# A fused token-embedding, attention and mixture-of-experts block: written-out group loops, Silu for tanh, and a re-ordered stretch

## The chip, the cores and the metric

The kernel runs on one core of a Trainium2 chip. The metric is the device time of one execution in microseconds (us); less is better. The core has five instruction streams that run side by side and meet at semaphores: TensorE (PE; its weight loads are listed as PEld), VectorE (DVE), ScalarE (ACT), GpSimd (POOL) and SyncE (SP), which here only issues DMAs.

## The reference

There are 32 sequences. Each has 25 image patches (a convolution with stride 16, plus bias and position) and 128 text tokens (rows of an embedding table, rounded to 1/1024 and clipped), so S = 153 tokens of width D = 192. One block follows:

```python
h = concat([conv_tokens, text_tokens], axis=1)
x = layernorm(h)
scores = q @ k.T / 4 + chebyshev_bias          # 12 heads of 16, per head a bias over (key - query)
h = h + softmax(scores) @ v
x = layernorm(h)
expert = lambda gw, uw, dw: silu(x @ gw) * (x @ uw) @ dw      # inner width 384
shared = expert(shared)
p = sigmoid(x @ router_w + routing_bias)       # 3 routed experts, the best 2 kept, weights p / (their sum)
h = h + shared + sum_e w_e * expert(e)
```

All of it is in float32.

## The kernel before, in words

The sequences are worked in G = 8 groups of NB = 4, so a group has 640 padded columns (COLS) and T = 5 token tiles of 128 rows: four of text (one per sequence) and one of all the images. To keep float32 accuracy on PE, operands are split in a high and a low part (w_hi, w_lo; x1t and x2t hold high and low), and one product is a run of five matmuls (`split_mm`, L846).

A group passes through these stages:
- tokens: gather (POOL), quantise (DVE), layernorm 1 (`norm`, L579 and L581, on DVE; the reciprocal root on POOL, L382), transposes by PE (`turn`, L858 and L859), high part by ACT (`high_x`, L419), low part by DVE (`split_x`, L588 and L589): x1t.
- q and k: six chunks (`qk`, L866 with L846). Each is split in three bf16 parts: high by ACT (`high_qk`, L440), the rest and the middle by DVE (`split_qk`, L597 and L600), low by POOL (`low_parts`, L388). Then 24 DMAs on SP's queue (`exchange`, L270) shuffle the parts into q_stack and k_stack.
- query scores: 12 steps s (one sequence and four heads each) in which PE forms scores by query (L899, L902) and DVE takes the row maxima (`maxima`, L612 and L615). The negated maxima are turned and put into the stacks.
- scores by key (L899), exponential by ACT (L448, L450), context by PE (L925, L929), added to the tokens by DVE.
- layernorm 2, transposes, x2t.
- `gate_up`: 24 steps j (12 chunks of the four experts' inner width by two halves of 320 columns). In each PE makes gate and up (ten matmuls of L846), ACT takes tanh of half the gate (L466), DVE forms hg = (th + 1) * gate (L690) and hid = hg * up (L694). Silu is gate * sigmoid(gate), which is half of (tanh(gate/2) + 1) * gate; the half is folded into the later weights.
- router: logits, exp on ACT (L458), 17 small operations on DVE in six pieces (`gates`, k = 0 to 5).
- down-projection: 20 units per group (5 tiles by 4 experts, six matmuls of L991 each). DVE adds each to the tokens with its weight (`combine`, L705).

The order on each engine is written out by hand. The down-projection of a group runs in the attention of the NEXT group: its first ten units (FIRST) alternate with the query scores, the others stand further on; that of the last group stands alone at the end (the tail). The next group's layernorm 1, x1t and q and k run inside `gate_up`: the table `between(j)` says what stands behind step j, and `among(s)` does the same for attention. ACT copies the residual tokens (`keep_tokens`, L434) after combine 9 of the group before.

Groups 0 and 7 are straight code; groups 1 to 6 are one pass each of a hardware loop (`Fori`) on PE, DVE, ACT and POOL (1 to 5 on SP). Inside it a semaphore's target depends on the group, so a wait compares with a register (`Count.wait`, L60):

```python
    def wait(self, eng, g, k=None):
        eng.wait_ge(self.handle, g * self.per + (self.per if k is None else k))
```

At the start the weights come in eight pieces, which are staged in a buffer that shares its memory with hid (four places), copied to w_hi by ACT and differenced to w_lo by DVE (`low_weights`, L711): pieces 1 to 3 inside the q and k split of group 0, pieces 4 to 7 in group 0 behind its query scores.

Of the kernel before, what the change touches and what calls it, by code (L numbers as in the profile page):

```python
# [5 lines left out]
ALU = mybir.AluOpType  # L6
# [7 lines left out]
P = 128  # L14
# [48 lines left out]
def build(nc, a):  # L63
    ctx = ExitStack()
    with ctx:
# [55 lines left out]
        pos_in = flat[:, 3700:3700 + D]  # L121
# [7 lines left out]
        th = sb("th", [P, 2, HALF])  # L129
        hg = sb("hg", [P, 2, HALF])  # L130
        rt = sb("rt", [P, 8, T, 3])
        logits = sb("logits", [4, T * P])
        alpha_t = flat[0:NORD, 4580:4580 + HEADS]
        cheb = flat[0:NORD, 4600:4600 + NORD * S]
        q_tab = flat[0:HEADS, 5600:5600 + 3 * NORD * PAD // 2].bitcast(BF16).rearrange("h (n c) -> h n c", c=PAD)
# [3 lines left out]
        w_loaded = [sem(f"w_loaded{i}") for i in range(4)]  # L139
# [26 lines left out]
        r_mm, r_z, r_exp, r_step = count("r_mm", 1), count("r_z", 1), count("r_exp", 1), count("r_step", 8)  # L166
        gu_done, (tanh_done, hg_done, hid_done) = count("gu_done", 4 * EC), (count(n, 2 * EC) for n in ("tanh_done", "hg_done", "hid_done"))
# [42 lines left out]
        def unit(u, tail=False):  # L210
# [8 lines left out]
            return v // 2, v % 2 + 2 * (u // FIRST), bank  # L219
# [29 lines left out]
        def _(sp):  # L249
# [60 lines left out]

# [32 lines left out]
            with sp.Fori(1, G - 2) as g:  # L343
                group(g)
# [867 lines left out]
```

## Time and the profile before

| | |
|---|---|
| median of three runs | 868.7 us (867.75 to 869.08) |
| the profiled execution | 868.46 us |
| its span, first to last instruction | 866.6 us |
| mean granted clock of TensorE | 0.958 |
| PE busy | 806.0 us (93%) |
| DVE busy | 630.3 us (73%) |

The profiled execution thus has 1.9 us around its span. An engine's share of busy time is an average over stages with different limits; what a change in a stage is worth is read from the waits in that stage. "issue" in the profile is time in which an engine waited for nothing that the profile shows. PEclk is the granted clock of TensorE, 1.00 being the higher of its two levels (2.4 GHz) and half of that the lower (1.2 GHz).

### The profile page before, as it was taken

How to read it: one execution, taken by the hardware profiler on the slowest of the kernel's cores; microseconds unless marked ns; L12 is line 12 of the kernel's file. 1: busy time of each engine (PE TensorE's matmuls, PEld its weight loads, DVE VectorE, ACT ScalarE, POOL GpSimd, SP SyncE). 2: the span in 40 equal slices, each digit the busy share in tenths (PEclk: the TensorE clock that was granted, in tenths of full speed). 3: DMA queues.
4: the chain of work that ended last, by engine and by line, in shares of the span. 5: the costliest groups of instructions: out<-in, count | busy, mean ns of one | idle time of the engine just before them, and what ended most of it. 6: DMA issues, size and time to landing. Idle time of an engine off the chain costs nothing.

```text
span 866.6 us, 19983 instructions
## 1 busy us (share of the span) xinstructions
PE 806.0 (93%) x7156; PEld 670.4 (77%) x7156; DVE 630.3 (73%) x1777; ACT 263.1 (30%) x641; POOL 125.3 (14%) x174
## 2 busy tenths in 40 slices
PE   3658899999989999999989999899998999999998
PEld 2435799858977788878888589786897778986998
DVE  5646897678875897758866788567887589765863
ACT  2223441143303442133311533024330344215230
POOL 2302120210202210211202102021020221010000
PEclk8558999999999999999999999899999999999999
DMA  7261022100401013000220104010040001300000
GB/s 222 78 225 41 2 69 69 41 20 5 137 3 41 24 31 108 16 27 22 79 61 22 38 4 124 16 41 20 4 138 2 23 23 44 95 5 20 5 1 22
DMA packets 36784, 42.64 MB, mean 49 GB/s; under 512 B 9335, under 2 KB 33815, under 8 KB 36509
## 3 DMA queue, kind: packets, MB, share of 16 engines
q1 hardware_dynamic: 35163, 38.21, 14.5%
q0 software_dynamic: 1536, 3.15, 1.3%
q8 instruction: 71, 1.16, 0.5%
q14 instruction: 14, 0.11, 0.0%
HBM read 13.47 MB, written 4.27 MB: 20 GB/s over the span
## 4 chain that ended last, share of the span: by engine, by line
PE 75%; DVE 16%; issue 5%; DMA 1%; ACT 1%; SPq 1%; POOL 1%; DVEq 0%; ACTq 0%; POOLq 0%
PE ps L846 32%; PE ps L991 20%; PE ps L899 7%; PE ps L902 4%; PE ps L929 4%; DVE hg L690 3%; PE ps L925 3%; DVE xn L579 2%; PE ps L940 1%; PE ps L852 1%; DVE x1t L589 1%; DVE x1t L588 1%; PE ps L890 1%; DVE hid L694 1%; DVE stats L566 1%
## 5 line engine op out<-in xcount | busy, mean ns | idle before, releaser
L846 PE MATMUL ps<-x2t,w_hi 128*128 128x320 f32 (+2 forms) x1200 | 302.1, 316 | 0.9 <-DVE x2t L589 0.9
L846 PE MATMUL ps<-x2t,w_lo 128*128 128x320 f32 (+2 forms) x800 | 240.6, 310 | 0.0
L846 PEld LDWEIGHTS ps<-x2t,w_hi 128*128 128x128 f32 (+1 forms) x1200 | 202.1, 185 | 5.2 <-issue 1.2
L991 PE MATMUL ps<-w_down,hid 128*128 128x192 f32 x960 | 193.4, 343 | 6.1 <-DVE hid L694 5.6
L991 PEld LDWEIGHTS ps<-w_down,hid 128*128 128x128 f32 x960 | 155.3, 192 | 18.5 <-DVE hid L694 6.8
L846 PEld LDWEIGHTS ps<-x2t,w_lo 128*128 128x128 f32 (+1 forms) x800 | 148.1, 185 | 2.3
L466 ACT ACTIVATE th<-ps 128x320 f32<-128x320 f32 x192 | 83.9, 437 | 137.8 <-PE ps L846 136.9
L690 DVE SCALAR_TENSOR_TENSOR hg<-th,ps 128x320 f32<-128x320 f32 x192 | 93.0, 484 | 30.2 <-ACT th L466 27.0
L694 DVE TENSOR_TENSOR hid<-hg,ps 128x320 f32<-128x320 f32 x192 | 93.6, 487 | 20.0 <-PE ps L846 0.5
L448 ACT ACTIVATE hid<-ps 128x612 f32<-128x612 f32 x96 | 65.4, 681 | 110.5 <-PE ps L902 110.5
L612 DVE TENSOR_REDUCE mx<-ps 128x4 f32<-128x612 f32 x96 | 76.2, 793 | 27.0 <-PE ps L902 21.9
L705 DVE SCALAR_TENSOR_TENSOR h<-ps,rt,h 128x192 f32<-128x192 f32 x120 | 50.0, 417 | 56.4 <-PE ps L991 50.9
L365 POOL DMA_INDIRECT tok<-in_table,token_ids x32 | 31.2, 975 | 245.3 <-ACT h L434 178.6
L899 PE MATMUL ps<-k_stack,q_stack 126*128 126x153 bf16 x384 | 46.2, 245 | 21.5 <-DMA k_stack<-qk_parts 13.7
L388 POOL TENSOR_TENSOR qk_parts<-qk_rest_txt,qk_parts 128x512 bf16<-128x512 f32 x24 | 27.9, 1162 | 150.4 <-DVE qk_parts L600 150.4
L899 PEld LDWEIGHTS ps<-k_stack,q_stack 126*128 126x128 bf16 x384 | 31.6, 103 | 22.8 <-issue 14.4
L846 PE MATMUL ps<-x1t,w_hi 128*128 128x512 f32 (+1 forms) x144 | 42.7, 360 | 3.3 <-DVE qk_rest_txt L597 1.3
L625 DVE COPY hid<-ps 128x128 f32<-128x128 f32 x96 | 27.1, 283 | 24.8 <-PE ps L929 24.3
L929 PE MATMUL ps<-hid,v_img 32*32 32x153 f32 x768 | 44.9, 304 | 0.0
L434 ACT ACTIVATE h<-tok 128x960 f32<-128x960 f32 x8 | 8.0, 1001 | 121.3 <-DVE h L705 121.3
L899 PE MATMUL ps<-q_stack,k_stack 128*128 128x153 bf16 x384 | 42.2, 233 | 2.0 <-DVE tok L563 2.0
L925 PE MATMUL ps<-hid,v_txt 128*32 128x153 f32 x768 | 43.5, 301 | 0.5 <-ACT hid L450 0.5
(111 smaller groups left out, 1003.8 us busy)
## 6 DMA issues: line engine op xcount, KB each, us to landing
q_stack<-qk_parts SPq DMA_DIRECT2D x48, 160.0 KB, 3.1
k_stack<-qk_parts SPq DMA_DIRECT2D x48, 160.0 KB, 3.0
q_stack<-qk_parts SPq DMA_DIRECT2D x48, 80.0 KB, 2.1
k_stack<-qk_parts SPq DMA_DIRECT2D x48, 80.0 KB, 2.1
hid<-in_w_split SPq DMA_DIRECT2D x8, 458.0 KB, 6.3
patches<-in_patches SPq DMA_DIRECT2D x8, 384.0 KB, 3.0
out<-h SPq DMA_DIRECT2D x8, 384.0 KB
w_down<-in_w_down SPq DMA_DIRECT2D x1, 1152.0 KB, 11.1
```

Source lines behind the costliest of these rows:

```text
L448: nc.scalar.activation(prob_t[s % 2].rearrange("p (k h) c -> p k (h c)", k=2), ps[:, bank:bank + 2, 0:2 * S], ACT.Exp, scale=0.25)
L466: nc.scalar.activation(th[:, j % 2], ps[:, GU_BANKS[j % 3][0], 0:HALF], ACT.Tanh, scale=0.5).then_inc(tanh_done.handle, 1)
L612: v.tensor_reduce(mx[:, c:c + 4].rearrange("p (k h) -> p k h", k=2), ps[:, bank:bank + 2, 0:2 * S].rearrange("p k (h c) -> p k h c", h=2), ...
L690: v.scalar_tensor_tensor(hg[:, j % 2], th[:, j % 2], 1.0, ps[:, bg, 0:HALF], ALU.add, ALU.mult).then_inc(hg_done.handle, 1)
L694: v.tensor_tensor(hid[:, ec, HALF * hf:HALF * (hf + 1)], hg[:, j % 2], ps[:, bu, 0:HALF], ALU.mult).then_inc(hid_done.handle, 1)
L705: v.scalar_tensor_tensor(h2[:, t], ps[:, bank, 0:D], rt[:, 7, t, e - 1:e] if e else 0.5, h2[:, t] if e else h1[:, t], ALU.mult, ALU.add).t ...
L846: ins = mm(out, l, r, start=(i == 0), stop=(i == 4))
L899: mm(ps[:, bank + i // 2, S * (i % 2):S * (i % 2 + 1)], left[rows, 4 * t + i, c:c + TXT], right[rows, 4 * t + i, c:c + S], start=True, sto ...
L902: ins = mm(ps[32 * i:32 * i + 32, bank, 2 * S:3 * S], left[rows, 4 * t + i, c + TXT:c + PAD], right[rows, 4 * t + i, c:c + S], start=True, ...
L925: mm(ps[32 * i:32 * i + 32, bank, 0:S], v_txt[:, b, 4 * t + i], prob_t[s % 2][:, i], start=True, stop=False)
L929: ins = mm(ps[q, bank, 0:S], v_img[q, b, t], prob_i[s % 2][q], start=False, stop=True)
L991: ins = mm(ps[:, bank, 0:D], hid[:, CH * e + c, P * t:P * (t + 1)], w_down[:, CH * e + c], start=(c == 0), stop=(c == CH - 1))
```

## The change

1. The five hardware loops become Python loops: the six middle groups are written out one behind the other, and every wait compares with a constant.
2. ACT computes Silu in the place of tanh, the DVE operation L690 goes, and hid is one product of the activated gate and up. The halves in the weights go too. Silu and Exp are not in one table set: ScalarE's program has 17 table loads in the place of one, before the first Silu of a group and before the router's Exp, which moves behind the 24 Silus.
3. The bf16 cast of the middle part of q and k moves from DVE (L600) to ACT (`mid_qk`).
4. `between` is written anew: layernorm 1 and x1t one step earlier, q and k at j = 6, 7, 8 (before 9, 10, 11), the last two tiles of x2t behind them at j = 9, 10 (before ahead, 7, 8). The waits of PE follow.
5. Pieces 1 to 5 of the gates (14 of the 17 DVE operations) move from j = 16 to 20 into the first five query-score steps of the next group; in the last group they stand ahead of the tail's combines. The ten units among the query scores are taken by expert (five tiles of the shared one, then five of the first routed one), and `keep_tokens` waits for combine 5.
6. At the start the staging buffer has eight places (the constants that lay beside it go elsewhere), so that SP issues all weight pieces, the tokens of group 1 and w_down ahead of the first exchange without a wait; DVE's memsets stand earlier; `low_weights` 1 to 7 stand behind the q and k split.

```diff
-        w_stage = [flat[:, i * 2 * WPIECE:(i + 1) * 2 * WPIECE].rearrange("p (k c) -> p k c", k=2) for i in range(4)]
+        w_stage = [flat[:, i * 2 * WPIECE:(i + 1) * 2 * WPIECE].rearrange("p (k c) -> p k c", k=2) for i in range(8)]
...
-        cheb = flat[0:NORD, 4600:4600 + NORD * S]
-        q_tab = flat[0:HEADS, 5600:5600 + 3 * NORD * PAD // 2].bitcast(BF16).rearrange("h (n c) -> h n c", c=PAD)
+        xn2_flat = xn[1][:].rearrange("p t c -> p (t c)")
+        cheb = xn2_flat[0:NORD, 0:NORD * S]
+        alpha_t = xn2_flat[0:NORD, NORD * S:NORD * S + HEADS]
+        pos_in = xn2_flat[:, NORD * S + HEADS:NORD * S + HEADS + D]
+        q_tab = q_stack[0:HEADS].rearrange("r h c -> r (h c)")[:, 0:3 * NORD * PAD].rearrange("h (n c) -> h n c", c=PAD)
...
-            return {0: [("ctx", 4)], 1: [("norm1", 2)], 2: [("x1", 0), ("norm1", 3)], 3: [("x1", 1), ("norm1", 4)],
-                    4: [("x1", 2), ("norm2", 3)], 5: [("x1", 3), ("norm2", 4)], 6: [("x1", 4)], 7: [("x2", 3)], 8: [("x2", 4)],
-                    9: [("qk", 0), ("qk", 1)], 10: [("qk", 2), ("qk", 3)], 11: [("qk", 4), ("qk", 5)],
-                    13: [("router", 0)], 15: [("logits", 0), ("gates", 0)], 16: [("gates", 1)], 17: [("gates", 2)],
-                    18: [("gates", 3)], 19: [("gates", 4)], 20: [("gates", 5)]}.get(j, [])
+            return {0: [("ctx", 4), ("norm1", 2)], 1: [("x1", 0), ("norm1", 3)], 2: [("x1", 1), ("norm1", 4)],
+                    3: [("x1", 2), ("norm2", 3)], 4: [("x1", 3), ("norm2", 4)], 5: [("x1", 4)],
+                    6: [("qk", 0), ("qk", 1)], 7: [("qk", 2), ("qk", 3)], 8: [("qk", 4), ("qk", 5)],
+                    9: [("x2", 3)], 10: [("x2", 4)], 13: [("router", 0)], 15: [("logits", 0), ("gates", 0)]}.get(j, [])
+        def among_maxima(s):
+            return [("gates", s + 1)] if s < 5 else []
...
-            return v // 2, v % 2 + 2 * (u // FIRST), bank
+            if u < FIRST:
+                return v % T, v // T, bank
+            return v // 2, v % 2 + 2, bank
+        def added_before(u):
+            t, e, _ = unit(u)
+            return next(i for i in range(u) if unit(i)[:2] == (t, e - 1)) + 1
...
+            for i in range(4, 8):
+                sp.dma_start(w_stage[i], a["w_split"][i]).then_inc(w_loaded[i], 16)
+            load_tokens(1)
+            sp.dma_start(w_down[:], a["w_down"]).then_inc(down_loaded, 16)
             exchange(0)
-            for i in range(4, 8):
-                sp.wait_ge(w_split, i - 3)
-                sp.dma_start(w_stage[i % 4], a["w_split"][i]).then_inc(w_loaded[i % 4], 16)
-            sp.dma_start(w_down[:], a["w_down"]).then_inc(down_loaded, 16)
...
-            load_tokens(1)
             group(0, first=True)
-            with sp.Fori(1, G - 2) as g:
+            for g in range(1, G - 2):
...
-                    comb_done.wait(act, n - 1, FIRST - 1)
+                    comb_done.wait(act, n - 1, T)
...
+            def mid_qk(n, i):
+                qk_sub.wait(act, n, i + 1)
+                nc.scalar.activation(qk_part(i, 1), qk_rest_of(i), ACT.Copy).then_inc(qk_mid.handle, 1)
...
-            def tanh(g, j):
+            def silu(g, j):
                 gu_done.wait(act, g, 2 * j + 1)
                 if j >= 2:
-                    hg_done.wait(act, g, j - 1)
-                nc.scalar.activation(th[:, j % 2], ps[:, GU_BANKS[j % 3][0], 0:HALF], ACT.Tanh, scale=0.5
-                                     ).then_inc(tanh_done.handle, 1)
+                    hid_done.wait(act, g, j - 1)
+                nc.scalar.activation(sg[:, j % 2], ps[:, GU_BANKS[j % 3][0], 0:HALF], ACT.Silu
+                                     ).then_inc(silu_done.handle, 1)
...
-                    tanh(g, j)
+                    silu(g, j)
...
-                        if what == "logits":
-                            router_exp(g)
                         if what == "x1" and left:
                             high_x(g + 1, i, x1t_done, x1_high, x1t, X1_BANK[i])
                         if what == "qk" and left:
                             high_qk(g + 1, i)
+                            if i % 2:
+                                mid_qk(g + 1, i - 1)
+                                mid_qk(g + 1, i)
+                router_exp(g)
             group(0, first=True)
-            with act.Fori(1, G - 1) as g:
+            for g in range(1, G - 1):
...
+                    qk_mid.wait(dve, n, i - 1)
                     qk_low.wait(dve, n, i - 1)
                 v.scalar_tensor_tensor(qk_rest_of(i), qk_source(i), qk_bias[:, i // 2:i // 2 + 1], qk_part(i, 0),
                                        ALU.add, ALU.subtract).then_inc(qk_sub.handle, 1)
-                qk_sub.wait(dve, n, i + 1)
-                v.tensor_copy(qk_part(i, 1), qk_rest_of(i)).then_inc(qk_mid.handle, 1)
...
-                bg, bu = GU_BANKS[j % 3]
-                tanh_done.wait(dve, g, j + 1)
-                v.scalar_tensor_tensor(hg[:, j % 2], th[:, j % 2], 1.0, ps[:, bg, 0:HALF], ALU.add, ALU.mult
-                                       ).then_inc(hg_done.handle, 1)
-                hg_done.wait(dve, g, j + 1)
+                silu_done.wait(dve, g, j + 1)
                 gu_done.wait(dve, g, 2 * j + 2)
-                v.tensor_tensor(hid[:, ec, HALF * hf:HALF * (hf + 1)], hg[:, j % 2], ps[:, bu, 0:HALF], ALU.mult
-                                ).then_inc(hid_done.handle, 1)
+                v.tensor_tensor(hid[:, ec, HALF * hf:HALF * (hf + 1)], sg[:, j % 2], ps[:, GU_BANKS[j % 3][1], 0:HALF],
+                                ALU.mult).then_inc(hid_done.handle, 1)
...
-                if e:
-                    comb_done.wait(dve, n, u)
-                v.scalar_tensor_tensor(h2[:, t], ps[:, bank, 0:D], rt[:, 7, t, e - 1:e] if e else 0.5,
-                                       h2[:, t] if e else h1[:, t], ALU.mult, ALU.add).then_inc(comb_done.handle, 1)
+                if not e:
+                    v.tensor_tensor(h2[:, t], ps[:, bank, 0:D], h1[:, t], ALU.add).then_inc(comb_done.handle, 1)
+                    return
+                comb_done.wait(dve, n, added_before(u))
+                if u == T:
+                    r_step.wait(dve, n, 9)
+                v.scalar_tensor_tensor(h2[:, t], ps[:, bank, 0:D], rt[:, 7, t, e - 1:e], h2[:, t], ALU.mult, ALU.add
+                                       ).then_inc(comb_done.handle, 1)
...
+            low_weights(0)
...
-                if i % 2:
-                    low_weights(1 + i // 2)
+            for i in range(1, 8):
+                low_weights(i)
...
+                    if not first:
+                        for _, k in among_maxima(s):
+                            gates(g - 1, k)
                 neg_low(g)
                 values(g)
-                if first:
-                    for i in range(4, 8):
-                        low_weights(i)
...
-            with dve.Fori(1, G - 1) as g:
+            for g in range(1, G - 1):
                 group(g)
             group(G - 1, left=0)
+            for k in range(1, 6):
+                gates(G - 1, k)
...
-                    x1_split.wait(pe, g + 1, t + 1)
+                    qk_sub.wait(pe, g + 1, t + 2)
...
-                            if i < 2:
-                                x2_split.wait(pe, g, i + 4)
...
-            with pe.Fori(1, G - 1) as g:
+            for g in range(1, G - 1):
```

PE at the loop's back edge before, the end of the last gate_up step, the branch (L1099) and the first down unit of the group before among the first query scores (L60 is `Count.wait`):

```order
L846 MATMUL ps<-x2t,w_lo 128x320
L1099 UNCONDITIONAL_BRANCH
L60 ISA [waits r_z]
L60 ISA [waits qk_sub]
L991 MATMUL ps<-w_down,hid 128x192 [waits hid_done]
L991 MATMUL ps<-w_down,hid 128x192 x2
L60 REGISTER_ALU
L60 ISA [waits hid_done]
L899 MATMUL ps<-k_stack,q_stack 128x153 [waits stacks_in]
```

The same place on PE after, between group 1 and group 2 (L863, L1006 and L916 are the former L846, L991 and L899):

```order
L863 MATMUL ps<-x2t,w_lo 128x320
L1006 MATMUL ps<-w_down,hid 128x192 [waits hid_done,qk_sub,r_z]
L1006 MATMUL ps<-w_down,hid 128x192 x2
L916 MATMUL ps<-k_stack,q_stack 128x153 [waits stacks_in,hid_done]
L916 MATMUL ps<-k_stack,q_stack 128x153 x3
```

The branch, the register arithmetic and the separate wait instructions are gone; the waits stand on the matmuls.

DVE before, in gate_up of a loop group from the last tile of x1t, x1(4), to the first of the two late tiles of x2t, x2(3); q and k follow two steps further on:

```order
L690 SCALAR_TENSOR_TENSOR hg<-th,ps 128x320 [waits tanh_done]
L694 TENSOR_TENSOR hid<-hg,ps 128x320 [waits gu_done,hg_done]
L588 TENSOR_TENSOR x1t<-ps,x1t 128x128 [waits x1_high]
L589 TENSOR_TENSOR x1t<-ps,x1t 64x128
L690 SCALAR_TENSOR_TENSOR hg<-th,ps 128x320 [waits tanh_done]
L694 TENSOR_TENSOR hid<-hg,ps 128x320 [waits gu_done,hg_done]
L588 TENSOR_TENSOR x2t<-ps,x2t 128x128 [waits x2_high]
L589 TENSOR_TENSOR x2t<-ps,x2t 64x128
```

DVE after, from x1(4) on (L704 is the one product that is left of L690 and L694; L603 and L604 are the split, L613 is the rest of q and k):

```order
L704 TENSOR_TENSOR hid<-sg,ps 128x320 [waits gu_done,silu_done]
L603 TENSOR_TENSOR x1t<-ps,x1t 128x128 [waits x1_high]
L604 TENSOR_TENSOR x1t<-ps,x1t 64x128
L704 TENSOR_TENSOR hid<-sg,ps 128x320 [waits gu_done,silu_done]
L613 SCALAR_TENSOR_TENSOR qk_rest_txt<-ps,qk_bias,qk_parts 128x512 [waits qk_high]
L613 SCALAR_TENSOR_TENSOR qk_rest_img<-ps,qk_bias,qk_parts 128x100 [waits qk_high]
```

Between two splits there is one operation of gate_up where there were two, and q and k follow x1(4) after one step.

ACT after, from the last Silus of group 1 into group 2 (L470 is the router's Exp, formerly L458; L440 is `keep_tokens`, L514 a copy that belongs to the next group's values):

```order
L476 ACTIVATE sg<-ps 128x320 [waits hid_done,gu_done] x10
L470 ACT_TABLE_LOAD
L470 ACTIVATE rt<-rt 128x15 [waits r_z]
L440 ACTIVATE h<-tok 128x960 [waits img_tokens,quant,comb_done]
L514 ACTIVATE ctx_n<-ps 128x192 [waits v_mm,added]
```

A table load and the Exp stand behind the last Silu, ahead of what ACT does for the next group.

## Rows read from the trace of the kernel before

**Rows 1.** The page: busy time by engine, and the chain that ended last.
```profile
PE 806.0 (93%) x7156; PEld 670.4 (77%) x7156; DVE 630.3 (73%) x1777; ACT 263.1 (30%) x641; POOL 125.3 (14%) x174
...
PE 75%; DVE 16%; issue 5%; DMA 1%; ACT 1%; SPq 1%; POOL 1%; DVEq 0%; ACTq 0%; POOLq 0%
```

**Rows 2.** Windows, one per group: stretch, length, busy PE PEld DVE ACT POOL, PEclk.
```profile
143.50:243.30 99.80, 97.73 (x895) 81.59 (x893) 77.70 (x221) 31.57 (x79) 15.31 (x21) 1.00 0.15 45
243.30:344.70 101.40, 97.96 (x894) 81.85 (x894) 76.85 (x220) 31.57 (x79) 15.29 (x21) 1.00 0.15 44
...
549.30:653.70 104.40, 100.48 (x894) 83.91 (x894) 76.86 (x219) 31.60 (x79) 15.32 (x21) 0.97 0.14 42
653.70:754.00 100.30, 97.99 (x895) 82.14 (x896) 75.97 (x218) 31.63 (x79) 15.30 (x21) 1.00 0.14 40
sum 610.50, PE 591.59 PEld 494.36 DVE 461.10 ACT 189.56 POOL 91.82; mean PE 98.60 PEld 82.39 DVE 76.85 ACT 31.59 POOL 15.30
```

**Rows 3.** Waits of PE: total, times, longest.
```profile
PE ps L899 <- issue: 6.7, 5, 1.8
PE ps L991 <- DVE hid L694: 5.6, 5, 1.5
```

**Rows 4.** PE's timeline at a back edge of the loop.
```profile
243.37 1.24 PE L991 MATMUL ps<-w_down,hid 128*128 128x192 f32 x6 [0.99 <-DVE hid L694]
...
246.01 0.23 PE L899 MATMUL ps<-k_stack,q_stack 126*128 126x153 bf16 x1 [1.20 <-issue]
```

**Rows 5.** Window of a loop group in which layernorm tiles stand in the gate_up stretch.
```profile
291.50:317.00 25.50, 24.37 (x186) 21.23 (x186) 22.24 (x70) 9.43 (x29) 1.63 (x4) 1.00 0.05 16
```

**Rows 6.** Timeline of PE and DVE inside that stretch.
```profile
309.05 0.32 PE L858 MATMUL ps<-ident,xn 128*128 128x128 f32 x1
311.25 0.33 PE L858 MATMUL ps<-ident,xn 128*128 128x128 f32 x1 [0.30 <-DVE x1t L589]
313.18 0.29 DVE L589 TENSOR_TENSOR x1t<-ps,x1t 64x128 fp32r<-64x128 f32 x1
313.53 0.33 PE L858 MATMUL ps<-ident,xn 128*128 128x128 f32 x1 [0.37 <-DVE x1t L589]
316.46 0.29 DVE L589 TENSOR_TENSOR x2t<-ps,x2t 64x128 fp32r<-64x128 f32 x1
```

**Rows 7.** Instruction groups by line: DVE's first operation after each tanh.
```profile
L690 DVE SCALAR_TENSOR_TENSOR hg<-th,ps 128x320 f32<-128x320 f32 x192 | 93.0, 484 | 30.2 <-ACT th L466 27.0
```

**Rows 8.** Timeline of the start, several engines.
```profile
17.69 1.21 POOL L382 TENSOR_TENSOR rstd<-var_eps,minus_half 128x5 f32<-128x5 f32 x1
20.38 1.53 DVE L579 TENSOR_SCALAR xn<-tok,mv,rstd 128x192 f32<-128x192 f32 x5
...
33.89 7.80 SPq L270 DMA_DIRECT2D q_stack<-qk_parts  x12
52.11 0.67 PE L899 MATMUL ps<-k_stack,q_stack 126*128 126x153 bf16 x4 [13.69 <-DMA k_stack<-qk_parts]
70.25 4.56 DVE L711 TENSOR_TENSOR w_lo<-hid,w_hi 128x916 fp32r<-128x916 f32 x4
75.17 0.43 PE L899 MATMUL ps<-q_stack,k_stack 128*128 128x153 bf16 x4 [1.95 <-DVE tok L563]
```

**Rows 9.** ScalarE's timeline: the table load, and the first tanh of a group.
```profile
0.73 1.28 ACT L476 ACT_TABLE_LOAD   x1 [0.73 <-PEq L1206]
...
298.28 0.44 ACT L466 ACTIVATE th<-ps 128x320 f32<-128x320 f32 x1 [1.53 <-PE ps L846]
```

**Rows 10.** The tail: the last tanh, the first combine, one small operation of the gates.
```profile
842.97 0.44 ACT L466 ACTIVATE th<-ps 128x320 f32<-128x320 f32 x1 [1.02 <-PE ps L846]
...
844.75 0.36 DVE L705 SCALAR_TENSOR_TENSOR h<-ps,h 128x192 f32<-128x192 f32 x1 [0.30 <-PE ps L991]
...
L656 DVE TENSOR_SCALAR rt<-rt 128x15 f32<-128x15 f32 x8 | 1.3, 168 | 0.0
```

**Rows 11.** Window of seven query-score steps of one group.
```profile
249.25:260.60 11.35, 11.35 (x101) 9.47 (x99) 9.81 (x21) 1.00 (x1) 0.00 (x0) 1.00 0.01 1
```

More of the change, by code:

```diff
@@ L128, in build @@
         rsum = sb("rsum", [P, HEADS])
-        th = sb("th", [P, 2, HALF])
-        hg = sb("hg", [P, 2, HALF])
+        sg = sb("sg", [P, 2, HALF])
         rt = sb("rt", [P, 8, T, 3])
         logits = sb("logits", [4, T * P])
-        alpha_t = flat[0:NORD, 4580:4580 + HEADS]
-        cheb = flat[0:NORD, 4600:4600 + NORD * S]
-        q_tab = flat[0:HEADS, 5600:5600 + 3 * NORD * PAD // 2].bitcast(BF16).rearrange("h (n c) -> h n c", c=PAD)
+        xn2_flat = xn[1][:].rearrange("p t c -> p (t c)")
[3 more added lines that the diff above has]
+        q_tab = q_stack[0:HEADS].rearrange("r h c -> r (h c)")[:, 0:3 * NORD * PAD].rearrange("h (n c) -> h n c", c=PAD)
         q_tab_rest = h2[0:HEADS].rearrange("h t d -> h (t d)")[:, 0:NORD * S]
-        w_loaded = [sem(f"w_loaded{i}") for i in range(4)]
+        w_loaded = [sem(f"w_loaded{i}") for i in range(8)]
         w_high, w_split = sem("w_high"), sem("w_split")
@@ L165, in build @@
         r_copied, r_turned = count("r_copied", 1), count("r_turned", 1)
-        r_mm, r_z, r_exp, r_step = count("r_mm", 1), count("r_z", 1), count("r_exp", 1), count("r_step", 8)
-        gu_done, (tanh_done, hg_done, hid_done) = count("gu_done", 4 * EC), (count(n, 2 * EC) for n in ("tanh_done", "hg_done", "hid_done"))
+        r_mm, r_z, r_exp, r_step = count("r_mm", 1), count("r_z", 1), count("r_exp", 1), count("r_step", 9)
+        gu_done, (silu_done, hid_done) = count("gu_done", 4 * EC), (count(n, 2 * EC) for n in ("silu_done", "hid_done"))
         down_done, comb_done, out_stored = count("down_done", E * T), count("comb_done", E * T), count("out_stored", 16 * (1 + NB))
@@ L409, in _ @@
             group(0)
-            with pool.Fori(1, G - 1) as g:
+            for g in range(1, G - 1):
                 group(g)
@@ L474, in high_weights @@
             def high_weights(i):
-                act.wait_ge(w_loaded[i % 4], 16 * (i // 4 + 1))
-                nc.scalar.activation(w_hi[:, :, WPIECE * i:WPIECE * (i + 1)], w_stage[i % 4], ACT.Copy
+                act.wait_ge(w_loaded[i], 16)
+                nc.scalar.activation(w_hi[:, :, WPIECE * i:WPIECE * (i + 1)], w_stage[i], ACT.Copy
                                      ).then_inc(w_high, 1)
@@ L488, in _ @@
                 high_qk(0, i)
+                if i % 2:
+                    mid_qk(0, i - 1)
+                    mid_qk(0, i)
             for i in range(4, 8):
@@ L710, in low_weights @@
                 c = slice(WPIECE * i, WPIECE * (i + 1))
-                v.tensor_tensor(w_lo[:, :, c], w_stage[i % 4], w_hi[:, :, c].bitcast(F32), ALU.subtract
+                v.tensor_tensor(w_lo[:, :, c], w_stage[i], w_hi[:, :, c].bitcast(F32), ALU.subtract
                                 ).then_inc(w_split, 1)
@@ L717, in _ @@
             v.memset(qk_parts[:].rearrange("p t s (b c) -> p (t s b) c", c=PAD)[:, :, S:PAD], 0.0)
+            v.memset(mx[:], 0.0)
+            v.memset(v_txt[:, :, :, HD:32], 0.0)
+            v.memset(v_img[:, :, :, HD:32], 0.0)
+            v.memset(ctxi[:], 1.0).then_inc(clear_done, 1)
+            dve.wait_ge(clear_done, 1)
+            v.memset(v_txt[:, :, :, HD:HD + 1], 1.0)
+            for q in range(4):
+                rows = slice(32 * q, 32 * q + IMG)
+                ins = v.memset(v_img[rows, :, :, HD:HD + 1], 1.0)
+            ins.then_inc(consts_ready, 1)
+            dve.wait_ge(consts_ready, 1)
             dve.wait_ge(tab_mm, 1)
@@ L740, in _ @@
                 mean_var(0, 0, t)
-            v.memset(mx[:], 0.0)
-            v.memset(v_txt[:, :, :, HD:32], 0.0)
-            v.memset(v_img[:, :, :, HD:32], 0.0)
-            v.memset(ctxi[:], 1.0).then_inc(clear_done, 1)
-            dve.wait_ge(clear_done, 1)
-            v.memset(v_txt[:, :, :, HD:HD + 1], 1.0)
-            for q in range(4):
-                rows = slice(32 * q, 32 * q + IMG)
-                ins = v.memset(v_img[rows, :, :, HD:HD + 1], 1.0)
-            ins.then_inc(consts_ready, 1)
-            dve.wait_ge(consts_ready, 1)
-            low_weights(0)
             for t in range(T):
@@ L955, in router @@
                 x2_split.wait(pe, g)
-                if left:
-                    qk_sub.wait(pe, g + 1)
                 for bank, c in ((6, slice(0, NB * TXT)), (7, slice(NB * TXT, T * P))):
@@ L1098, in _ @@
             group(0, first=True)
-            with pe.Fori(1, G - 1) as g:
+            for g in range(1, G - 1):
                 group(g)
```

6 lines of the change are left out of this document (3 added, 3 removed).

## The prediction

> **What bounds the kernel now.** I read the page first: PE is busy 806.0 of 866.6 us and holds 75% of the chain that ended last, so only PE's idle time, its clock, and the stretches in which PE waits can give anything [rows 1]. Nothing in the change takes a matmul away. So the question is where PE stands idle, and I looked at windows cut at the first down unit of each group, then at PE's waits, then at the timeline in the places that they name.
>
> The windows show that the six middle groups are not alike. Together they take 610.5 us. The one that is entered from straight code takes 99.8, the next 101.4 with nearly the same PE work (97.73 and 97.96 busy), one 104.4 at a mean clock of 0.97, and the last 100.3 [rows 2]. The waits say what the loop adds: PE waits five times, 5.6 us in all, ahead of the first down unit, and five times, 6.7 us in all, ahead of a query score a little later, and the second kind is "issue", a wait for nothing that the profile shows [rows 3]. Five is the number of back edges. The timeline puts both pieces at the edge: 0.99 before the first down unit and 1.20 nine matmuls later [rows 4]. The first piece bears the name of DVE's hid, but a straight entry needs the same hid, and the group that is entered so is the short one.
>
> Inside a group PE is nearly full: of the 99.8, 97.73 are busy, and one edge piece of 0.99 lies in it, so about 1.1 is left. That is found in one stretch: where layernorm tiles stand among the gate_up steps, PE is busy 24.37 of 25.50, that is 1.13 idle [rows 5]. There the transposes wait 0.30 and 0.37 for DVE's x1t split, and DVE has no gap: it is the bound of the stretch, with one turn per 2.28 us (311.25 to 313.53) [rows 6].
>
> **The change part by part.** The sum is made against the profiled execution, 868.46 us, 0.24 under the median.
>
> *Loops written out.* The branch, the register arithmetic and the separate waits at the edge go. A group without an edge takes 99.8 less the 0.99 at its end [rows 2, 4], 98.8. Six of them take 592.8, where 610.5 are spent: **-17.7**. Of this 12.3 are the stalls of [rows 3]; the remaining 5.4 are mostly busy time at a lower granted clock (the group at 0.97 has 100.48 busy where its like has 97.96: 2.5) [rows 2]. Among the six the low clock came only in groups that begin behind an edge, so I count it with the edge. If the stalls go and the dips stay, the gain is 12.3; that is the lower bound. The upper is 17.7.
>
> The Trainium skill, "Runtime: NRT & Kernel Launch", section on instruction fetch, says that fetching runs ahead along straight code and that a taken branch makes it start anew, which would make both pieces the branch's own, the one named "hid" too. By the row's own name the 5.6 would stay and the sum would be 5.6 higher.
>
> *One DVE operation less per step.* L690 goes, 192 of 484 ns [rows 7]. In the stretch in question DVE's 2.28 per turn becomes 2.28 - 0.48 = 1.80, and PE without its wait needs 2.28 - 0.37 = 1.91 [rows 6]: PE becomes the bound there. Of the 1.13 idle I keep 0.4, since the new order puts q and k one step behind x1(4), where the old had more between: 0.75 for each of six groups, **-4.5**. Bounds: nothing, and 6 x 1.13 = 6.8. Elsewhere PE doesn't wait for DVE, so the other L690s are worth nothing.
>
> *The cast on ACT.* ACT is busy 31.6 of 100 us in a group [rows 2]; six casts more, between Silus that wait for PE anyway, cost **0**. Were they late, the low parts on POOL and the exchange behind them would be next, and these now start three steps earlier.
>
> *Table loads.* A load takes 1.28 on ACT, and ACT sat idle 1.53 before the first tanh of a group [rows 9]; the load waits for nothing and fits, and hid of this step is wanted only much later. The second load, ahead of the router's Exp, stands behind all Silus, where ACT's next work is the following group's. Both **0** in groups 0 to 6. Uncovered they would cost 1.28 each, eight before the first Silu: up to 10.
>
> *Gates among the maxima.* 14 operations of about 0.168 [rows 10] are 2.35 per group. In seven query-score steps of 11.35 us DVE is busy 9.81 [rows 11]: 0.22 free a step, 2.0 over nine. DVE falls behind by about a microsecond in the first five steps and catches up in the rest: **0**, at worst 0.35 for each of seven groups, 2.5, which would show ahead of the transposes of the maxima.
>
> *The start.* The first norm began at 20.38, while the reciprocal root was ready at 17.69 + 1.21 = 18.90 [rows 8]; between them DVE did memsets and a piece of the weights, which now lie elsewhere: -1.45. The rest of the way to the first scores at 52.11 is a chain of PE, ACT and DVE and then 12 DMA issues on SP, which took 7.80 for the like dozen [rows 8]; that is not changed, and SP's new issues stand ahead of the exchange, when nothing is ready for it. Behind the query scores four weight differences of DVE, 4.56, held up the attention, and PE waited 1.95 [rows 8]. They move into the 13.69 that PE waits for the exchange anyway: -1.5, since the other DVE work in that place remains. Together **-3.0**, from -1.5 (the norms alone) to -5 (the cast too).
>
> *The tail.* The last tanh begins at 842.97 and ends at 843.41; the first combine came at 844.75 [rows 10]. Now a table load of 1.28, an Exp of 15 columns (I take 0.2, near the 0.168 of a gate operation of that size) and 14 gates (2.35) stand between the last Silu and that combine: 843.4 + 1.3 + 0.2 + 0.1 + 2.35 = 847.4, that is 2.6 later. The tail alternates between few banks, so PE can go on for a unit or so: **+2.3**. Bounds 1 and 3.
>
> Sum: 868.46 - 17.7 - 4.5 - 3.0 + 2.3 = 845.56, **845.5 us**. The terms' bounds give 840 to 851 for this case.
>
> **The rivals.**
>
> *A, a table switch that isn't hidden.* The Silu of the first step is held up at the head of gate_up and PE fills its three pairs of banks and stops. For it: the slack between 1.53 and 1.28 is a quarter of a microsecond [rows 9]. Against it: PE has two more pairs of banks to fill before it would stop. Price: the 1.28 at eight places is 10.2, so at most 855.7, likelier half of that, 851. The Trainium skill, "ScalarE: Activation LUTs", section on what a table load costs, adds a drain of about 1.38 us to the load's own 1.28; by that the switch would overrun the idle time by 1.13 a group, which by itself would be 9.0 over eight groups and 854.5.
>
> *B, the stall at the edge is not the branch's.* The first piece is put down to DVE's hid [rows 3], and a hid that is late is late without a loop. And nothing yet shows a long straight program to be fetched without gaps. Against it: the straight entry. Price: all 12.3 stay, 845.5 + 12.3 = 857.8.
>
> *C, the other side: DVE is late for q and k.* Before, the turn of x1(4) began at 309.05 and DVE ended its split at 313.47, 4.4 later; the turn of x2(4) began at 313.53 and its split ended at 316.75, 3.2 later [rows 6]. That lag cost nothing, since two or three gate_up steps stood between it and the matmuls that read it. Now one step stands there, and q and k or the second half of gate_up come 1.91 behind the turn. With the old lag PE would stand 2.5 and 1.3 in each of six groups, 22.8, and the 4.5 of DVE's relief would not come: 845.5 + 4.5 + 22.8 = 872.8, slower. It decides itself at DVE's pace: under 1.91 per turn no lag builds up, over it the lag grows by each turn. At 1.80 there is little room, but the row for the removed operation is plain.
>
> *D, better still.* The clock stays at its higher level through the start and no idle is left in gate_up: 6.8 instead of 4.5, 5 instead of 3, and the tail hidden: 836 to 840.
>
> **How the numbers follow.** The sum's own case 0.71 (840 to 851); A 0.10; B 0.07; C 0.04; D 0.08. From 839 to 856 holds the first, A, and little of D; some 0.16 is left out. A change of 0.2%, 1.7 us, is about what a measurement of this kernel can tell from none. Faster by more 0.93; C is slower, 0.04; 0.03 lies between, for mixtures of B and C.
>
> **What would show it.** Right: no "issue" ahead of query scores at the five borders, groups of about 98 us, all alike, with PEclk 1.00; no waits of transposes for DVE's x1t; first scores near 50.5; PE's wait at the first context under 0.5; the first combine of the tail near 3.9 behind the last Silu. Wrong: gaps of PE at new places in straight code (B); a wait of gate_up's third or fourth step on hid at each group's head (A); waits of q and k for x1t, or of gate_up step 12 for x2t (C); a transpose of the maxima that waits for DVE (the gates).

## The result and the profile after

The changed kernel takes 842.16 us (median of four runs, 841.34 to 845.71) against 868.23 us: ratio 0.9705, 95% interval 0.9686 to 0.9725. The forecast was 845.5 us, with a range of 839 to 856. The profiled execution has 841.34 us and a span of 839.5, so 27.1 us of span are to be placed. The six middle groups give 26.4 of them (610.5 before, 584.1 now), the stretch up to the first border 3.6 (143.39 in the full timeline of PE before, 139.78 now), and the last group with its tail takes 2.9 back (112.7 and 115.6).

The page, and the windows by group (columns as in [rows 2]); they answer to [rows 1] and [rows 2]:

```profile
PE 793.3 (94%) x7156; PEld 667.7 (80%) x7156; DVE 506.4 (60%) x1537; ACT 299.7 (36%) x705; POOL 124.2 (15%) x174
...
139.78:237.14 97.36, 96.79 (x897) 82.01 (x896) 60.96 (x189) 36.22 (x88) 15.21 (x21) 1.00 0.16 45
...
626.55:723.90 97.35, 96.87 (x896) 82.09 (x895) 60.96 (x189) 36.23 (x88) 15.23 (x21) 1.00 0.14 41
723.90:839.50 115.60, 108.60 (x964) 93.82 (x962) 61.87 (x189) 30.56 (x67) 5.32 (x9) 1.00 0.03 10
```

All six groups now have the same length within 0.02 us and the higher clock level throughout, where before they had 99.8 to 104.4. PE's matmuls are as many as before (7156).

PE's timeline at a border, at the q and k of a group, in the last group and in the tail:

```profile
237.14 1.14 PE L1006 MATMUL ps<-w_down,hid 128*128 128x192 f32 x6
238.11 0.43 PE L916 MATMUL ps<-k_stack,q_stack 126*128 126x153 bf16 x4
...
204.44 0.73 PE L863 MATMUL ps<-x1t,w_hi 128*128 128x512 f32 x2 [0.28 <-DVE x1t L604]
...
736.00 1.24 PE L1006 MATMUL ps<-w_down,hid 128*128 128x192 f32 x6 [0.78 <-DVE h L719]
...
818.24 2.06 PE L1006 MATMUL ps<-w_down,hid 128*128 128x192 f32 x11 [1.97 <-DVE h L714]
```

The border of [rows 4] has no wait left. A group has one new wait, for x1(4) ahead of q and k, and the end has two: 0.78 for a combine in the last group and 1.97 for the tail's first combine.

### The profile page after: what moved, and what is told of

Read it like the earlier page. It is cut to its first block, busy times and chain, and to the rows that moved or that the text cites. A ratio compares the mean times of both kernels' runs of the same rounds, so it can differ in the third digit from the quotient of the medians.

```text
span 839.5 us, 18328 instructions
## 1 busy us (share of the span) xinstructions
PE 793.3 (94%) x7156; PEld 667.7 (80%) x7156; DVE 506.4 (60%) x1537; ACT 299.7 (36%) x705; POOL 124.2 (15%) x174
## 4 chain that ended last, share of the span: by engine, by line
PE 83%; DVE 9%; issue 3%; DMA 1%; ACT 1%; POOL 1%; SPq 1%; ACTq 0%; DVEq 0%; POOLq 0%
PE ps L863 40%; PE ps L1006 20%; PE ps L916 7%; PE ps L919 4%; PE ps L946 4%; PE ps L942 3%; PE ps L957 2%; DVE xn L594 2%; PE ps L869 2%; PE ps L907 1%; PE ps L875 1%; DVE x1t L604 1%; SPq L278 1%; DVE mx L626 1%; DVE hid L704 1%
## 5 line engine op out<-in xcount | busy, mean ns | idle before, releaser
L863 PE MATMUL ps<-x2t,w_hi 128*128 128x320 f32 (+2 forms) x1200 | 302.3, 316 | 0.9 <-DVE x2t L604 0.9
L863 PE MATMUL ps<-x2t,w_lo 128*128 128x320 f32 (+2 forms) x800 | 240.7, 310 | 0.0
L863 PEld LDWEIGHTS ps<-x2t,w_hi 128*128 128x128 f32 (+1 forms) x1200 | 202.3, 185 | 5.2 <-issue 1.4
L1006 PE MATMUL ps<-w_down,hid 128*128 128x192 f32 x960 | 189.9, 338 | 3.3 <-DVE h L714 2.0
L704 DVE TENSOR_TENSOR hid<-sg,ps 128x320 f32<-128x320 f32 x192 | 93.5, 487 | 145.0 <-PE ps L863 122.8
L1006 PEld LDWEIGHTS ps<-w_down,hid 128*128 128x128 f32 x960 | 152.9, 189 | 14.6 <-DVE h L714 2.3
L863 PEld LDWEIGHTS ps<-x2t,w_lo 128*128 128x128 f32 (+1 forms) x800 | 147.9, 185 | 2.4
L476 ACT ACTIVATE sg<-ps 128x320 f32<-128x320 f32 x192 | 83.5, 435 | 126.8 <-PE ps L863 125.1
L458 ACT ACTIVATE hid<-ps 128x612 f32<-128x612 f32 x96 | 65.4, 681 | 107.7 <-PE ps L919 107.7
L916 PE MATMUL ps<-k_stack,q_stack 126*128 126x153 bf16 x384 | 44.7, 242 | 16.6 <-DMA k_stack<-qk_parts 15.4
L385 POOL TENSOR_TENSOR var_eps<-mv,eps 128x1 f32<-128x1 f32 (+2 forms) x40 | 7.8, 195 | 309.2 <-DVE mv L586 309.2
L916 PEld LDWEIGHTS ps<-k_stack,q_stack 126*128 126x128 bf16 x384 | 31.3, 101 | 23.8 <-issue 15.5
L863 PE MATMUL ps<-x1t,w_hi 128*128 128x512 f32 (+1 forms) x144 | 41.0, 348 | 3.7 <-DVE x1t L604 2.4
L916 PE MATMUL ps<-q_stack,k_stack 128*128 128x153 bf16 x384 | 41.9, 232 | 0.5 <-DVE tok L578 0.5
L916 PEld LDWEIGHTS ps<-q_stack,k_stack 128*128 128x128 bf16 x384 | 26.3, 98 | 15.6 <-issue 14.0
```

Source lines behind the costliest of these rows:

```text
L458: nc.scalar.activation(prob_t[s % 2].rearrange("p (k h) c -> p k (h c)", k=2), ps[:, bank:bank + 2, 0:2 * S], ACT.Exp, scale=0.25)
L476: nc.scalar.activation(sg[:, j % 2], ps[:, GU_BANKS[j % 3][0], 0:HALF], ACT.Silu).then_inc(silu_done.handle, 1)
L704: v.tensor_tensor(hid[:, ec, HALF * hf:HALF * (hf + 1)], sg[:, j % 2], ps[:, GU_BANKS[j % 3][1], 0:HALF], ALU.mult).then_inc(hid_done.hand ...
L863: ins = mm(out, l, r, start=(i == 0), stop=(i == 4))
L916: mm(ps[:, bank + i // 2, S * (i % 2):S * (i % 2 + 1)], left[rows, 4 * t + i, c:c + TXT], right[rows, 4 * t + i, c:c + S], start=True, sto ...
L1006: ins = mm(ps[:, bank, 0:D], hid[:, CH * e + c, P * t:P * (t + 1)], w_down[:, CH * e + c], start=(c == 0), stop=(c == CH - 1))
```

## The experiments

The reasons on trial: the borders were PE's own branch, DVE's second operation was what idled PE in gate_up, and the switch of tables is hidden. The profile after can't tell these apart, since all came at once. Group lengths are the sharper measure: those of the changed kernel and of its variants that touch only the tail or the activation are all 97.34 to 97.40. The medians of the kernel before, which ran again beside each round of experiments, go from 868.0 to 869.3. In two kernels below single groups differ by up to 0.4, and there the sum over the six groups is used (610.5 for the kernel before, 584.1 for the changed one).

**Loops alone.** The kernel before with this edit, five times:

```diff
-            with pe.Fori(1, G - 1) as g:
+            for g in range(1, G - 1):
```

> The kernel before with its five group loops written out and nothing else changed. Theory (both pieces of PE's wait at a border, and the clock dips behind it, are the back edge's own): groups of 99.0 us each, 868.2 - 16.7 = about 851.5 us, no wait for hid and no issue wait at the borders; 856 if the dips stay. Rival (the piece named after DVE's hid is a late hid, not the branch): that piece of 5.6 us stays, 857 to 862 us, and PE still waits about 1 us for hid at five borders.

Measured: 844.57 us, ratio 0.9705 (0.9646 to 0.9764). No wait for hid is left at the borders, so the rival is out. But the gain is 24, not 16.7. Windows of the first and of the fifth middle group:

```profile
142.47:240.30 97.83, 97.26 (x896) 81.81 (x895) 76.54 (x220) 31.68 (x79) 15.35 (x21) 1.00 0.15 45
...
534.13:632.31 98.18, 97.31 (x896) 81.87 (x895) 76.41 (x220) 31.68 (x79) 15.34 (x21) 1.00 0.16 45
```

Four groups have 97.83 and two 98.18, 587.7 in all, where a group of before without its edge had 99.0. So some 1.1 us a group inside the group went with the loops, with hg and the old order in place. The theory missed something.

**All loops, PE's loop alone, the other four alone.** The changed kernel with hardware loops put back on the named engines, for example:

```diff
-            for g in range(1, G - 1):
+            with pe.Fori(1, G - 1) as g:
```

> The changed kernel with all five hardware loops put back, all else as changed. Theory: the borders cost what they cost before, 12.3 us of stalls and up to 4.4 us of lower clock: 842.2 + 12.3 to 16.7 = 854.5 to 859 us. Rival (with DVE's hid earlier now, the piece named after it is gone without the branch going): only 6.7 us of issue waits come back, about 849 us.

> The changed kernel with the hardware loop put back on PE alone; SP, GpSimd, ACT and DVE stay written out. Theory (it is PE's own back edge that counts): the same as with all loops, 854.5 to 859 us. Rival (the edges of the other engines make the work late that PE waits for): a good part is missing, under 850 us.

> The changed kernel with the hardware loops put back on SP, GpSimd, ACT and DVE; only PE stays written out. Theory: these engines have idle time at the border, so 842 us, within 1.5. Rival: over 847 us, with PE waits for DVE or ACT at five borders.

Measured: 861.63 us (ratio 0.9884), 860.29 us (0.9882) and 846.88 us (0.9735). PE's loop alone brings back all but about a microsecond of what the five bring back, and both are above the 859 expected. Its border, with all the other engines written out:

```profile
340.89 1.24 PE L1006 MATMUL ps<-w_down,hid 128*128 128x192 f32 x6 [1.05 <-DVE hid L704]
...
343.78 0.25 PE L919 MATMUL ps<-k_stack,q_stack 126*32 126x153 bf16 x4 [1.38 <-issue]
```

Both pieces of [rows 4] are there, the one named after hid too, though DVE runs straight code. Of the four groups that lie between two edges, two run at clock 1.00 and take 100.43 and 99.82, that is 3.1 and 2.5 more than 97.36; the other two (101.24 and 102.98) run at a lower mean clock, 0.98 and 0.97, as in [rows 2]. The pages count the DMA packets that bring instructions; with PE's loop, and without it:

```profile
q8 instruction: 71, 1.16, 0.6%
...
q8 instruction: 57, 0.93, 0.5%
```

With the other four loops alone it is 57 too. So the run with PE's loop brings in 14 more packets of instructions, and two packets of this queue fall in the few microseconds around the border shown (337 to 343). That the two waits are waits for these packets fits the rows, but no run shows it apart.

The other four loops cost 0.7 a group (98.0): behind the border PE waits about 0.5 for a combine of DVE. Which of the four makes it late was not tried one by one:

```profile
242.19 1.24 PE L1006 MATMUL ps<-w_down,hid 128*128 128x192 f32 x6 [0.52 <-DVE h L714]
```

That is 4.7 us over the changed kernel, where at most 1.5 was the expectation: the theory's "only PE's edge counts" was too strong.

**DVE's loop alone, in the kernel before.** The kernel of the first experiment with `dve.Fori` put back. What was missing above should be DVE's waits through registers.

> The kernel before with the loops of PE, ACT, GpSimd and SP written out and DVE's hardware loop kept. Theory (the idle time in gate_up came from DVE's waits through registers, which take DVE some 0.09 us each and let it fall behind): the waits of 0.30 and 0.37 us for x1t come back, groups of about 99.0 beside what DVE's own back edge costs (up to 0.7), 844.6 + 6 x 1.2 to 1.8 = 852 to 855 us. Rival (DVE's pace was held by the other engines' loops): groups of 97.8 to 98.5, 845 to 849 us.

Measured: 850.64 us, ratio 0.9794 (0.9768 to 0.9819), groups of 98.9. A window of a group and PE's and DVE's timeline in gate_up:

```profile
340.68:439.58 98.90, 97.71 (x896) 81.86 (x895) 76.90 (x220) 31.56 (x79) 15.31 (x21) 1.00 0.15 44
...
308.41 0.33 PE L858 MATMUL ps<-ident,xn 128*128 128x128 f32 x1 [0.37 <-DVE x1t L589]
310.70 0.33 PE L858 MATMUL ps<-ident,xn 128*128 128x128 f32 x1 [0.38 <-DVE x1t L589]
...
306.75 0.49 DVE L690 SCALAR_TENSOR_TENSOR hg<-th,ps 128x320 f32<-128x320 f32 x1
307.36 0.49 DVE L694 TENSOR_TENSOR hid<-hg,ps 128x320 f32<-128x320 f32 x1
```

The same two operations in the kernel with all loops written out:

```profile
306.78 0.49 DVE L690 SCALAR_TENSOR_TENSOR hg<-th,ps 128x320 f32<-128x320 f32 x1
307.31 0.49 DVE L694 TENSOR_TENSOR hid<-hg,ps 128x320 f32<-128x320 f32 x1
```

The operations last the same; the wait between them makes their distance 0.61 with a register and 0.53 with a constant. In the loop a register instruction of `Count.wait` (L60), which works out a target, stands between the two and itself waits for hg; written out, the second operation carries that wait. It is the only distance in such a step that differs: from L694 to the split (L588) it is 0.40 and from the split (L589) to the next L690 0.32 in both kernels, where DVE has no idle time between them. So not every wait through a register costs DVE time, but this one does, once in each step. In the stretch where DVE has no gap the 0.08 add up until PE waits for x1t, the very waits of [rows 6]. Groups come to 98.9 (593.4 in all), the edge-free length of before. The median is a little under the 852 expected, since DVE's edge costs PE nothing here.

**hg alone.** The first experiment's kernel without L690; hid is th * up, another function, and there is no table switch.

```diff
-                v.scalar_tensor_tensor(hg[:, j % 2], th[:, j % 2], 1.0, ps[:, bg, 0:HALF], ALU.add, ALU.mult
-                                       ).then_inc(hg_done.handle, 1)
-                hg_done.wait(dve, g, j + 1)
...
-                v.tensor_tensor(hid[:, ec, HALF * hf:HALF * (hf + 1)], hg[:, j % 2],
+                v.tensor_tensor(hid[:, ec, HALF * hf:HALF * (hf + 1)], th[:, j % 2],
```

> The kernel before with its loops written out and without the operation hg (hid is tanh * up, another function); the order of the work is the old one and there is no table switch. Theory now (most of the idle time in gate_up came from the waits through registers on DVE, not from hg): groups go from 97.83 to about 97.4 us, so 844.6 - 2.5 = about 842 us. Rival (the prediction's term: hg is worth 0.75 us a group even so): groups of about 97.1, about 840 us.

Measured: 838.25 us, ratio 0.9662 (0.9640 to 0.9685), groups of 96.76 to 97.12, 581.2 in all; the last of them:

```profile
626.50:723.40 96.90, 96.61 (x897) 82.07 (x895) 65.90 (x195) 32.29 (x79) 15.40 (x21) 1.00 0.14 41
```

The rival holds, and more: hg is worth 6.4 us over the six groups (587.7 and 581.2), 1.07 a group on top of the loops. And this kernel is ahead of the changed one, whose groups have 97.36 with the same single operation.

**The old order in the changed kernel.** `between` as before (q and k at steps 9 to 11, x2t's late tiles ahead of them, the gates where the change put them), with PE's waits to match.

> The changed kernel with the old order of gate_up and nothing else: q and k at steps 9 to 11, the late tiles of x2t ahead of them. Theory: groups of 96.9 in the place of 97.36, no wait of PE ahead of q and k, 842.2 - 2.8 = about 839.4 us. Rival: 842 us.

Measured: 839.34 us, ratio 0.9671, groups of 96.90, and no wait ahead of q and k in the middle groups. The new order costs 0.48 us a group (584.1 and 581.2 in all). The 581.2 is also that of the experiment before, which has neither Silu nor the casts on ACT nor the moved gates: as far as the sums tell, these three together cost and give nothing in the middle groups.

**A second DVE operation in the new order.** In the changed kernel. Nothing reads hg here: hid is still the product of sg and up, so the output is not another function, as the expectation has it, but the same.

```diff
                 silu_done.wait(dve, g, j + 1)
+                v.scalar_tensor_tensor(hg[:, j % 2], sg[:, j % 2], 0.0, ps[:, GU_BANKS[j % 3][0], 0:HALF], ALU.mult, ALU.add
+                                       ).then_inc(hg_done.handle, 1)
+                hg_done.wait(dve, g, j + 1)
```

> The changed kernel with a second DVE operation per gate_up step again (a product and sum of the size of the one removed, which only copies the gate; hid is then gate * up, another function). Theory (in the new order q and k follow x1t after one step, so DVE's pace of about 2.1 us per turn with two operations against PE's 1.67 leaves x1(4) late): PE waits 1 to 2 us a group ahead of q and k, 850 to 858 us. Rival (once the loops are written out, DVE's second operation costs little, as the kernel before with its loops written out shows): 842 to 846 us.

Measured: 874.54 us, ratio 1.008 (1.0057 to 1.0103): slower than the kernel before, for all its written-out loops. PE's waits, and one of them:

```profile
PE ps L867 <- DVE x1t L605: 17.5, 8, 2.5
...
414.10 0.73 PE L867 MATMUL ps<-x1t,w_hi 128*128 128x512 f32 x2 [2.46 <-DVE x1t L605]
```

The expectation of 850 to 858 was far too low. This is rival C of the prediction, with its mechanism: it had 2.5 for x1t, and 2.46 is there. That its price of 872.8 us is near is partly chance, as its 1.3 for x2t is only 0.4 here and it did not count the clock. Groups take 102.1, more than the waits add, as five of the six run at a mean clock of 0.98, and the sixth, at 1.00, takes 100.56. From 1.3 us behind the end of the wait shown the clock stands at its lower level for 3.4 us:

```profile
415.42:418.84 3.42, 3.42 (x16) 3.42 (x15) 1.42 (x3) 2.28 (x5) 1.01 (x1) 0.50 0.00 0
```

This is straight code, so a dip of the clock doesn't need a back edge. The new order stands on the removed operation.

**Tanh for Silu in the changed kernel**, so that the switches go and nothing else; the output is another function.

```diff
-                nc.scalar.activation(sg[:, j % 2], ps[:, GU_BANKS[j % 3][0], 0:HALF], ACT.Silu
+                nc.scalar.activation(sg[:, j % 2], ps[:, GU_BANKS[j % 3][0], 0:HALF], ACT.Tanh
```

> The changed kernel with Tanh for Silu and nothing else changed: hid is tanh(gate) * up, so the output is another function, but the instructions are the same without the 16 table switches. Theory (the switch of 1.28 us is hidden, 0.23 us of ACT's idle time is left at the first Silu): 842 us, within 1, but for the tail, where the load before the router's Exp stood in the way: 1.3 less, so 841. Rival (the switches cost, by a drain or at the head of gate_up): 9 to 20 us less, under 835.

Measured: 842.10 us, groups of 97.37. Sixteen table loads are worth nothing in the groups; the tail has 114.8 for 115.6. ACT in the changed kernel, at the head of gate_up and behind its last Silu:

```profile
191.78 1.28 ACT L476 ACT_TABLE_LOAD   x1
193.29 0.44 ACT L476 ACTIVATE sg<-ps 128x320 f32<-128x320 f32 x1 [0.23 <-PE ps L863]
...
237.06 1.28 ACT L470 ACT_TABLE_LOAD   x1
238.35 0.22 ACT L470 ACTIVATE rt<-rt 128x15 f32<-128x15 f32 x1
```

The load ends 0.23 before the Silu's data are there, and the Exp starts 0.01 behind its load.

**The tail.** The gates behind the first combines:

```diff
-            for k in range(1, 6):
-                gates(G - 1, k)
             for u in range(E * T):
                 combine(G - 1, u, tail=True)
+                if u < 5:
+                    gates(G - 1, u + 1)
```

> The changed kernel, in the tail the five pieces of the gates stand behind the first five combines in the place of ahead of them. Theory (PE's wait of 1.97 us in the tail is for the first combine, which stood behind the gates): that wait goes, 842.2 - 2.0 = about 840 us. Rival (the first combine that needs the gates is now the late one, since the table load and Exp hold the gates until 1.6 us behind the last Silu): about 841.5 us, with a wait for the sixth combine.

Measured: 840.48 us, ratio 0.9684; the wait of 1.97 is gone and the last stretch has 113.4 in the place of 115.6.

**The last group's long product, and all together.** The wait of 0.78 stands behind this pair, GpSimd's and DVE's rows in the changed kernel:

```profile
733.15 2.21 POOL L379 TENSOR_TENSOR h<-h,v_bias 128x960 f32<-128x960 f32 x1 [30.40 <-ACT h L440]
733.17 2.22 DVE L696 TENSOR_TENSOR rt<-rt 128x15 f32<-128x15 f32 x1
```

Two kernels: the tail's edit with gates 4 and 5 both at s = 3; and that with the old order too.

> The kernel with the tail's gates behind its first combines, and the fifth piece of the gates one query-score step earlier, beside the fourth. Theory (in the last group the gates' last product, 2.22 us for 0.17, ran at the same time as GpSimd's bias addition of 2.21 and was held by it; one step earlier it is done before ACT has copied the tokens for that addition): no operation of 2.2 us on DVE, PE's wait of 0.78 in the last group goes, 840.5 - 1.0 = 839.5 us. Rival (another DVE operation with two inputs takes its place): 840.5 us, with the long operation on another line.

> The kernel of the run before with the old order of gate_up on top (q and k at steps 9 to 11, the late tiles of x2t ahead of them). Theory (the new order costs 0.46 us a group, 97.36 against 96.90, since q and k wait for x1(4)): groups of 96.9, 839.5 - 2.8 = about 836.5 us, faster than both kernels. Rival (the short groups were due to the missing table switch or the old place of the gates): groups of 97.4, about 839.5 us.

Measured: 839.48 us (ratio 0.9673) and 836.13 us (0.9632, 0.9606 to 0.9658). The long product is gone; L696 in the first of the two:

```profile
L696 DVE TENSOR_TENSOR rt<-rt x8: 174/175/175, 148.3 to 819.3; 128x15 f32<-128x15 f32 x8
```

The last stretch is 112.5 in both, what it was before the change, and 0.9 less than with the tail's edit alone; the medians, 1.0 apart, are too near to tell that. The second kernel has groups of 96.90. It beats both kernels, by 32 and 6 us.

## Why the prediction came out, and where its steps missed

- **Borders.** Right in place and cause: 12.3 us of waits and the dips of the clock went, and PE's loop alone brings them back. From the kernel before to the one with DVE's loop alone the six groups go from 610.5 to 593.4, that is 17.1; the term was 17.7, as the edge-free group was taken as 98.8 and measured 98.9. The dips were counted as the edge's, but the run with two DVE operations has them in straight code, behind waits of PE of 2.46. The Trainium skill, "Runtime: NRT & Kernel Launch", section on instruction fetch, says that a taken branch whose target is not among the pages that the engine holds makes it fetch that page before it goes on; the trace agrees, in that both pieces, 1.05 and 1.38, and 14 more packets of instructions are there with PE's loop alone.
- **Loops written out, inside the group.** This is the step that failed: the term counted the jump only. The change says that each wait compares with a constant, and I gave that no price. It is worth 5.7 us over the six groups: 593.4 with DVE's loop, 587.7 without. I had put the whole of that idle time at L690's door, though the row showed only that DVE was late, not what slowed it. The trace of before held the difference already, in a step of a loop group (distance 0.61) and in one of the last group, which is straight code (0.52):

```profile
309.59 0.49 DVE L690 SCALAR_TENSOR_TENSOR hg<-th,ps 128x320 f32<-128x320 f32 x1
310.20 0.49 DVE L694 TENSOR_TENSOR hid<-hg,ps 128x320 f32<-128x320 f32 x1
...
841.98 0.49 DVE L690 SCALAR_TENSOR_TENSOR hg<-th,ps 128x320 f32<-128x320 f32 x1 [0.46 <-ACT th L466]
842.50 0.49 DVE L694 TENSOR_TENSOR hid<-hg,ps 128x320 f32<-128x320 f32 x1
```

The 0.08 stands in the wait for hg, which goes with L690 too. So the split between this term and the next holds only for taking the loops out first. In the changed kernel, where hg is gone, the loops of DVE and three others cost 0.7 a group, 0.5 of it at a combine. Together the two gave 12.2 us (593.4 to 581.2), 2.0 a group, where the prediction saw 1.13 of idle time and set 6.8 as the upper bound.
- **One DVE operation less.** Forecast 0.75 a group net of the new order. With the loops written out the operation is worth 1.07, the new order takes 0.48 of it, so 0.59 net. The 0.4 kept back for q and k behind x1(4) was right in place and about in size (a wait of 0.28 in a middle group, and what stopping costs beside it).
- **The middle groups together.** 17.1 for borders, 5.7 for the waits, 6.4 for hg, less 2.9 for the order: 26.3, of 26.4 measured. Forecast: 22.2.
- **PE's own pace.** 2.28 less the wait shown gave 1.91 a turn; in the changed kernel turns come every 1.67 to 1.70. A turn with a wait of 0.37 in the timeline had thus cost about 0.6: the matmuls next to a wait lose their overlap as well (the last one ahead of a turn starts 0.15 before it in the changed kernel and started 0.67 before it there), so idle time taken from such rows is a lower bound.
- **Start.** First scores at 50.67 for 52.11, as forecast (1.4); the wait of 1.95 for the weights is 0.50, also as forecast. In this pair the start is 3.6 shorter, of which a part is chance: the same new start ends at 139.78 to 141.27 in the profiles of the changed kernel and of its variants that touch only the tail, the order or the activation, the old one at 142.18 to 142.88 in three experiments and 143.39 before. By the means of these it is 2.4 shorter, where 3.0 was the forecast.
- **Tables.** Hidden, as forecast. The Trainium skill, "ScalarE: Activation LUTs", section on what a table load costs, adds a drain of about 1.38 us to each switch; here none shows, with 0.01 us from the load's end to the Exp, and the measurement decides.
- **Gates among the maxima.** No wait in the middle groups, as forecast. In the last group they met GpSimd, which nothing in the trace of before shows.
- **Tail.** +2.3 forecast, +2.9 measured: 2.0 is the wait for the first combine, and about 1 the long product. The first combine came 3.8 behind the end of the last Silu, as forecast (3.9).
- **The range.** 840 to 851 is not what the terms' bounds add up to: with 12.3 for the borders, nothing for L690, 1.5 for the start and 3 for the tail they give 857.7. 851 is the case in which the dips of the clock alone stay.

That the total came as near as 4 us is in part luck: the missed gain of the waits (5.7) was partly paid by two terms next to it that were too large, the borders by 0.6 and L690 with the new order by 1.0, and in this pair a start better by 0.6 and a tail worse by 0.6 cancelled.

## What to carry to other kernels

When an engine is late in a loop, compare the same stretch in straight code before blaming an operation: the waits can be part of what slows it. A back edge is worth most on the engine that has no idle time, and something on the engine that this one waits for. A new order that moves a consumer closer to its producer should be tried apart from the relief that makes it possible; here the relief alone was worth more than both.

## What the runs showed of the hardware

- Between two DVE operations of which the second needs the first, a wait through a register, with its register instruction between them, made the second start about 0.08 us later than a wait with a constant (0.61 and 0.53 between the same two operations).
- A back edge on PE cost 2.5 to 3.1 us a group at clock 1.00, in two waits, the second one some ten matmuls behind the jump; the first is labelled in the trace with DVE's hid, and that label was wrong, since it was there with DVE in straight code and gone without PE's loop.
- DVE's product of two small tiles took 2.22 us for 0.174 when it began 0.02 us behind an addition of 2.21 us on GpSimd, and ended with it. The Trainium skill, "SBUF — State Buffer", section "SBUF: two separate sides", says that a DVE operation with two inputs in SBUF and a GpSimd operation that reads SBUF exclude each other for a whole instruction; the rows agree, and one step earlier the product took 0.175.
